# Second summing layer of a graph network: table in two float32r parts, counts widened on the chip, 12 gathered and 40 dense chunks to a turn

## The edit

The table of the second layer is held as two float32r parts (the value cast to float32r, and the rest), instead of three bf16 parts, so that the dense product has 2 matmuls a tile instead of 3. Both operands of such a matmul are float32r, so VectorE copies the bf16 counts, 7 tiles at a time (1680 elements a partition), into a ring of two float32r blocks (`wide`), one copy ahead of TensorE, and the scans of a turn move behind the first copies of the next one. The loads of counts are cut in two. A turn of both layers has 12 gathered and 40 dense chunks in place of 16 and 36, so the dense products have 240 columns in place of 216; the first layer keeps its three bf16 parts. The gathers use three of the four slots.

```diff
-POOL_CH = 16
-DENSE_CH = 36
+POOL_CH = 12
+DENSE_CH = 40
...
-PRODUCTS_AT = (6, 15, 24, 33)
+PRODUCTS_AT = (8, 21, 34)
...
+SPLIT = 4
...
+        halves = sb("halves", [P, 2, TILES, F], F32R)
...
+            wide = lent.enter_context(nc.sbuf_tensor("wide", [P, 2 * TG, DC], F32R))
...
         def unit(s, h, pair):
-            return (h * UNITS + s) % SLOTS, 2 * UNITS // SLOTS * pair + (h * UNITS + s) // SLOTS
+            return s, 2 * pair + h
...
+                        more = k == 1 and not (isinstance(i, int) and i in (0, FT - 1))
+                        if more:
+                            sp.wait_ge(widened, TURNS * (i - 1) + SPLIT)
+                            load_counts(i + 1, 1 - h, 0)
...
-                            sp.wait_ge(applied[k], i)
-                            load_counts(i + 1, 1 - h)
+                        elif more:
+                            sp.wait_ge(widened, TURNS * i)
+                            load_counts(i + 1, 1 - h, 1)
...
-                            wait_alone(pool, turned[k], i * UNITS + s - SLOTS + 1)
+                            wait_alone(pool, turned[k], (i - 1) * UNITS + s + 1)
...
-                        nc.scalar.copy(parts[:, 0, bass.ds(i * TG, TG), :], own[group]).then_inc(part_hi[1], 1)
+                        nc.scalar.copy(halves[:, 0, bass.ds(i * TG, TG), :], own[group]).then_inc(part_hi[1], 1)
...
                     def reuse(i, h, pair, first):
 
-                        pe.wait_ge(counts_here[h], 16 * (pair + 1))
                         pe.wait_ge(parts_done[k], TURNS)
                         wait(pe, scanned[k], 2 * (i - 1))
                         for j in range(DENSE_CH):
                             for a in range(TILES * j // DENSE_CH, TILES * (j + 1) // DENSE_CH):
-                                for q in range(3):
-                                    mm = nc.tensor.matmul(bank_a[:, h, 0:DC], parts[:, q, a, :],
-                                                          counts[h][:, a, :], start=(a == 0 and q == 0),
-                                                          stop=(a == TILES - 1 and q == 2))
+                                b, at = a // TG, a % TG
+                                if at == 0:
+                                    pe.wait_ge(widened, TURNS * i + b + 1)
+                                for q in range(2):
+                                    mm = nc.tensor.matmul(bank_a[:, h, 0:DC], halves[:, q, a, :],
+                                                          wide[:, (h + b) % 2 * TG + at, :], start=(a == 0 and q == 0),
+                                                          stop=(a == TILES - 1 and q == 1))
+                                if at == TG - 1:
+                                    mm.then_inc(block_used, 1)
...
                     def reuse(i, h, pair, first):
-                        if not (isinstance(i, int) and i == FT - 1):
-                            next_window(i + 1, 1 - h)
-                            offsets(i + 1, 1 - h)
-                        scan_gathered(i, h, pair, isinstance(i, int) and i == 0)
-                        scan_dense(i, h)
+                        for b in range(TURNS):
+                            if b in (0, SPLIT):
+                                dve.wait_ge(counts_here[h][b // SPLIT], 16 * (pair + 1))
+                            wait(dve, block_used, TURNS * i + b - 1)
+                            at = (h + b) % 2 * TG
+                            nc.vector.tensor_copy(wide[:, at:at + TG, :], counts[h][:, b * TG:(b + 1) * TG, :])\
+                               .then_inc(widened, 1)
+                            past = not (isinstance(i, int) and i == 0)
+                            if b == 1:
+                                if past:
+                                    scan_gathered(i - 1, 1 - h, pair if h == 1 else pair - 1,
+                                                  isinstance(i, int) and i == 1)
+                                if not (isinstance(i, int) and i == FT - 1):
+                                    next_window(i + 1, 1 - h)
+                                    offsets(i + 1, 1 - h)
+                            if b == 2 and past:
+                                scan_dense(i - 1, 1 - h)
...
-                def part_rest_of(i):
...
+                    nc.vector.tensor_tensor(halves[:, 1, bass.ds(i * TG, TG), :], own[:, bass.ds(i * TG, TG), :],
+                                            halves[:, 0, bass.ds(i * TG, TG), :].bitcast(F32), ALU.subtract)\
                        .then_inc(parts_done[1], 1)
```

More of the change, by code:

```diff
@@ L74 @@
 F32 = mybir.dt.float32
+F32R = mybir.dt.float32r
 BF16 = mybir.dt.bfloat16
@@ L105, in program @@
         words = 9 * EB + 4 * GE + GE + 2 * HEADS + 5 * F
-        second = 3 * TILES * F // 2 + TILES * DC // 2 + 2 * TG * F + 4 * P // 2 + 4 * (CELLS + CELLS % 2) // 2 \
-            + 2 * PC + TC + TG * 6
+        second = 2 * TILES * F + TILES * DC // 2 + 2 * PC + TC
         words = max(words, second)
-        region = sb("region", [P, words])
+        with ExitStack() as lent:
+            region = lent.enter_context(nc.sbuf_tensor("region", [P, words], F32))
+        halves = sb("halves", [P, 2, TILES, F], F32R)
+        sb("region_end", [P, words - 2 * TILES * F])
         xin = sb("xin", [P, TILES, F])
@@ L144, in program @@
         parts = part([P, 3, TILES, F], BF16)
+        rest = part([P, TG, F])
+        hot_low = part([P, 4, P], BF16)
+        hot_cell = part([P, 4, CELLS + CELLS % 2], BF16)
+        assert taken[0] <= 2 * TILES * F
+        taken[0] = 2 * TILES * F
         counts = [part([P, TILES, DC], BF16),
@@ L148, in program @@
                   .rearrange("p (a c) -> p a c", c=DC)]
-        rest = part([P, TG, F])
-        hot_low = part([P, 4, P], BF16)
-        hot_cell = part([P, 4, CELLS + CELLS % 2], BF16)
         hot_off = part([P, 2, POOL_CH, WIN])
         col_m = part([P, 2, TC], BF16)
-        xn = part([P, TG, F])
-        stats = part([P, TG, 6])
         assert taken[0] <= words
@@ L161, in program @@
         mask_row = part([P, GE], BF16)
-        assert taken[0] <= 3 * TILES * F // 2 + TILES * DC // 2
+        xn = part([P, TG, F])
+        stats = part([P, TG, 6])
+        assert taken[0] <= 2 * TILES * F + TILES * DC // 2
         src_t = sb("src_t", [P, EB], U32)
@@ L326, in program @@
         kept = sems("kept", 1)
-        applied = sems("applied", 2)
+        applied = sems("applied", 1)
+        widened = sem("widened")
+        block_used = sem("block_used")
         counts_out = sems("counts_out", 2)
-        counts_here = sems("counts_here", 2)
+        counts_here = [sems(f"counts_here{h}_", 2) for h in range(2)]
         part_hi = sems("part_hi", 2)
-        rest_hi = sems("rest_hi", 2)
-        part_mid = sems("part_mid", 2)
+        rest_hi = sems("rest_hi", 1)
+        part_mid = sems("part_mid", 1)
         parts_done = sems("parts_done", 2)
@@ L530, in _, with load_counts @@
             for k in range(3):
-                def load_counts(i, h):
-                    sp.dma_start(counts[h].rearrange("p a c -> p (a c)"), kept_counts[bass.ds(i * P, P), :])\
-                      .then_inc(counts_here[h], 16)
+                def load_counts(i, h, n):
+                    a, b = ((0, SPLIT * TG), (SPLIT * TG, TILES))[n]
+                    sp.dma_start(counts[h][:, a:b, :].rearrange("p a c -> p (a c)"),
+                                 kept_counts[bass.ds(i * P, P), a * DC:b * DC]).then_inc(counts_here[h][n], 16)
                 def short():
@@ L547, in turn @@
                                          counts[h].rearrange("p a c -> p (a c)")).then_inc(counts_out[h], 16)
-                        elif not (isinstance(i, int) and i in (0, FT - 1)):
-                            sp.wait_ge(applied[k], i)
-                            load_counts(i + 1, 1 - h)
+                        elif more:
+                            sp.wait_ge(widened, TURNS * i)
+                            load_counts(i + 1, 1 - h, 1)
                     def store(i, h):
@@ L566, in short @@
                         sp.wait_ge(applied[k], FT)
-                        load_counts(0, 0)
-                        load_counts(1, 1)
+                        for n in range(4):
+                            load_counts(n // 2, n // 2, n % 2)
                 def general():
@@ L933, in front @@
                     nc.scalar.copy(agg_t[:, :, :], na).then_inc(agg_t_copied, 1)
-                def part_mid_of(i):
-                    act.wait_ge(rest_hi[1], i + 1)
-                    nc.scalar.copy(parts[:, 1, bass.ds(i * TG, TG), :], rest[:, :, :]).then_inc(part_mid[1], 1)
                 def y_mid_of(i):
@@ L946, in back @@
                     if k == 0:
-                        if not (isinstance(i, int) and i == 0):
-                            part_mid_of(i - 1)
                         act.wait_ge(tab_ready, n + 1)
@@ L951, in back @@
                         act.wait_ge(own_done, i + 1)
```

(29 more changed lines are left out.)

## The computation

```python
def _gcn_conv(x, src, dst, W, b):
    h = x @ W.T
    src_a, dst_a = concatenate([src, loop]), concatenate([dst, loop])
    norm = dinv[src_a] * dinv[dst_a]
    msg = h[src_a] * norm[:, None]
    return segment_sum(msg, dst_a, num_segments=n) + b
h = relu(_gcn_conv(x, src, dst, W1, b1))
x = layernorm(x + _gcn_conv(h, src, dst, W2, b2))
...
pooled = relu((x[src] * edge_weight[:, None]) @ pool_w.T + pool_b)
aggregate = maximum(segment_max(pooled, dst), 0)
x = layernorm(x + relu(concatenate([x, aggregate]) @ final_w.T + final_b))
```

## Where the time went without the edit

| what | us |
|---|---|
| median of 3 runs (3625.31 to 3628.32) | 3627.4 |
| the profiled execution's own time | 3624.86 |
| its span in the profile | 3623.1 |
| first summing layer, about | 178 to 904 |
| node steps after it | 904 to 977 |
| second summing layer | 977 to 1601 |

### Profiler output for the unedited kernel

How to read it: one execution, slowest core, us unless ns; L and a number is a source line. 1 busy time by engine, 2 the same in 40 slices (tenths; PEclk the granted TensorE clock), 3 DMA queues, 4 the chain that set the end, 5 groups by cost and what they waited for, 6 DMA issues and landing times.

```text
span 3623.1 us, 79374 instructions
## 1 busy us (share of the span) xinstructions
PE 3141.1 (87%) x22288; PEld 2263.3 (62%) x22288; DVE 2230.1 (62%) x6415; ACT 1317.4 (36%) x3403; POOL 2524.6 (70%) x2661
## 2 busy tenths in 40 slices
PE   3299999999589999976999999999999999999983
PEld 1188888888489898975555555555555555555543
DVE  5688888887500000028677777777777777777767
ACT  5366666665200000004333333333333333333330
POOL 4556666665577777774777777777777777777765
PEclk9999999999699999988999999999999999999995
DMA  7345544554456565652555555555555555555552
GB/s 202 102 161 176 175 166 162 169 175 168 138 184 213 185 215 186 212 157 64 142 146 146 147 145 146 146 148 146 149 144 146 147 145 145 148 144 147 145 136 71
DMA packets 291048, 560.67 MB, mean 155 GB/s; under 512 B 65717, under 2 KB 178610, under 8 KB 282978
## 3 DMA queue, kind: packets, MB, share of 16 engines
q1 hardware_dynamic: 204082, 376.46, 31.3%
q0 software_dynamic: 86832, 182.82, 20.4%
HBM read 344.93 MB, written 214.10 MB: 154 GB/s over the span
## 4 chain that ended last, share of the span: by engine, by line
PE 63%; DMA 10%; issue 9%; POOL 7%; DVE 7%; ACT 3%; DVEq 1%; ACTq 0%; POOLq 0%; SPq 0%
PE bank_d L1166 24%; PE bank_a L1053 12%; PE bank_a L1028 10%; DMA got<-table,idx_win 6%; POOL got L743 6%; PE bank_d L1041 6%; PE bank_c L1075 4%; PE bank_b L1134 3%; PE bank_a L1142 2%; ACT got L901 2%; PE bank_c L1142 2%; DMA region<-dst_rows,head_idx 1%; DVE region L1522 1%; POOL got L735 1%; PE bank_b L1067 1%
## 5 line engine op out<-in xcount | busy, mean ns | idle before, releaser
L743 POOL DMA_INDIRECT got<-table,idx_win x1452 | 1373.1, 946 | 482.2 <-issue 364.2
L1166 PE MATMUL bank_d<-region 128*128 128x512 bf16 x5880 | 1354.6, 384 | 0.0
L743 POOL DMA_INDIRECT got<-table,idx_turn x992 | 944.2, 952 | 462.8 <-issue 330.1
L1166 PEld LDWEIGHTS bank_d<-region 128*128 128x128 bf16 x5880 | 582.8, 99 | 633.5 <-issue 28.0
L1585 DVE TENSOR_SCALAR region<-bank_d 128x512 bf16<-128x512 bf16 x1960 | 704.0, 412 | 54.6 <-PE bank_d L1166 35.8
L901 ACT ACTIVATE got<-got,wgt_t 128x128 f32<-128x128 f32 x1452 | 463.7, 390 | 299.7 <-DMA got<-table,idx_win 298.3
L895 ACT COPY rows<-bank_b 128x512 f32<-128x512 f32 x403 | 235.9, 585 | 832.7 <-PE bank_b L1134 827.7
L1596 DVE TENSOR_TENSOR_SCAN scan<-mask,scan,bank_a 128x512 f32<-128x512 bf16 x241 | 308.1, 1278 | 190.8 <-PE bank_a L1142 190.5
L1522 DVE TENSOR_SCALAR region<-bank_d,cell_t 128x294 bf16<-128x294 bf16 x1116 | 403.0, 361 | 0.0
L1075 PE MATMUL bank_c<-region 128*128 128x294 bf16 x1116 | 328.3, 295 | 60.9 <-DVE region L1522 59.3
L1482 DVE TENSOR_TENSOR_SCAN scan<-region,scan,bank_d 128x96 f32<-128x96 bf16 x60 | 24.8, 414 | 551.3 <-PE bank_d L1041 549.9
(11 more groups left out here) (190 smaller groups left out, 3099.6 us busy)
## 6 DMA issues: line engine op xcount, KB each, us to landing
scan_rows<-rows SPq DMA_DIRECT2D x403, 256.0 KB
mask<-max_mask SPq DMA_DIRECT2D x363, 128.0 KB
kept_counts<-region SPq DMA_DIRECT2D x16, 2646.0 KB
region<-kept_counts SPq DMA_DIRECT2D x16, 2646.0 KB
kept_counts<-xin SPq DMA_DIRECT2D x15, 2646.0 KB
xin<-kept_counts SPq DMA_DIRECT2D x15, 2646.0 KB
got<-table,idx_win POOLq DMA_INDIRECT x1452
got<-table,idx_turn POOLq DMA_INDIRECT x992
```

What stands on the lines that cost most here:

```text
L743: nc.gpsimd.indirect_dma_start(got[:, s, c, :], None, table[k][:, :], bass.IndirectOffsetOnAxis(ap=window[:, c:c + 1], axis=0))\
L1166: a = nc.tensor.matmul(pick_bank, parts[:, n, t, :], hot_src[:, t % HOTS, :], start=(t == 0 and n == 0), stop=(t == TILES - 1 and n == 2))
```

## Timing with the edit

New time over old: 0.9971, so close to no change.

The changed kernel takes 3615.3 us (median of 14 runs, 3607.0 to 3622.73) against 3626.64 us before (14 runs). The ratio is 0.9971, with a 95% interval of 0.9964 to 0.9979: about 10 us faster, a tenth of what was forecast. The profiled execution took 3607.0 us, the fastest of the 14, so the spans differ by a little more (3605.2 against 3623.1 us).

A forecast was written before the change was run, and what follows sets the result against it. GpSimd's gathers, with VectorE's widening close behind, were to bound the second layer at 15 to 16 us a turn: about 140 us less there, 35 us more in the first layer, near -105 us, so 3522 us, range 3455 to 3630 us.

The forecast's parts named there:

- The direction: Whole kernel: faster than before, given 0.74; same 0.02, slower 0.24.
- the sum: Whole kernel: about 140 us less in the second summing layer and 35 us more in the first, near -105 us.
- the second layer: Second summing layer: a turn takes 15 to 16 us instead of 20.0 us, about 140 us less.
- With 12 gathers GpSimd needs 15.0 us a turn: Second summing layer: gathers follow each other every 1.25 us, 0.94 us work and 0.30 us issue; 16 took 20.0 us.
- The float32r matmuls: Second summing layer, TensorE: 98 matmuls of 240 columns take some 11 us a turn, with three products about 14 us.
- The risk that was named: Second layer: float32r at two cycles a column, 98 matmuls 20 us, turn 23 us, kernel near 3750 us; slower overall 0.24.
- VectorE's own time: Second summing layer: seven widening copies up to 2.0 us each, 14 us a turn at most, plus about 1.5 us scans.
- The first layer: First summing layer, TensorE: more columns 1.5 us, builds 0.5 us, one product less 0.9 us; about 1.1 us a turn, 35 us.

The follow-up runs named there:

- the slower copies on VectorE: The changed kernel with VectorE's widening copies walked column by column over the tiles (stride 240), same data: 3800.36 us (one run).

## Afterwards

### Why the prediction was wrong

The direction was right and the size wrong: forecast was 3522 us, 105 us less; measured was 3615.3 us, 10 us less by the ratio. The measured time lies inside the stated range (3455 to 3630 us), but through the width of the range and not through the sum: the second layer gained 62 us where 140 us were forecast.

- **The gathers of the second layer.** The step that failed is "With 12 gathers GpSimd needs 15.0 us a turn". It took the gather's 0.94 us and 0.30 us of issue as fixed. VectorE's new copies, which widen the counts to float32r, lengthen it to 1.193 us on average, so 12 gathers need 18 us, and the layer lasted 562 us where about 480 us were forecast. This is the main cause: with the copies on ScalarE and all else as changed, the gather took 0.944 us, the layer 477 us and the kernel 3525.44 us. That this is within 4 us of the forecast is in part luck: the first layer cost 53 us there instead of 35, and the second gained 147 us instead of 140. The prediction counted VectorE's and GpSimd's work side by side, and asked only whether each fits into the turn.
- **The sign was in the trace of before.** In its node steps gathers run beside VectorE's work. This is the timeline there, in the order of start (start, length, engine, line, what):

```profile
928.56 1.90 DVE L1708 SCALAR_TENSOR_TENSOR res<-bank_b,dinv,bias 128x128 f32<-128x128 f32 x7 [1.37 <-DMA table<-tab]
929.56 0.95 POOL L735 DMA_INDIRECT got<-col_rows,node_win  x1 [0.30 <-issue]
...
931.87 1.08 DVE L1684 TENSOR_TENSOR region<-region 128x896 bf16<-128x896 f32 x1
...
932.10 1.68 POOL L735 DMA_INDIRECT got<-col_rows,node_win  x1 [0.30 <-issue]
932.87 1.92 DVE L1658 SCALAR_TENSOR_TENSOR agg<-got,has,own 128x128 f32<-128x128 f32 x7
934.08 1.53 POOL L735 DMA_INDIRECT got<-col_rows,node_win  x1 [0.30 <-issue]
...
948.61 1.93 DVE L1658 SCALAR_TENSOR_TENSOR agg<-got,has,own 128x128 f32<-128x128 f32 x7 [1.11 <-DMA got<-col_rows,node_win]
948.63 0.94 POOL L735 DMA_INDIRECT got<-col_rows,node_win  x1 [0.30 <-issue]
```

  Beside operations that read a PSUM bank (`bank_b`) the gather takes 0.95 us; two gathers that start during operations whose two tensors both lie in SBUF take 1.68 and 1.53 us. Not every such gather is longer: the one at 948.63 starts beside the same seven short operations (L1658) as the one at 934.08 and takes 0.94 us. The six gathers that start during a long one (128x896, two tensors in SBUF) between 926 and 956 us all end 0.82 us after it and take 0.98 to 1.68 us. The first layer hid the effect: there VectorE is busy four fifths of the time but builds its one-hots from PSUM, and the gathers take 0.943 us (window 208 to 904):

```profile
L743 POOL DMA_INDIRECT got<-table,idx_turn x452 | 426.3, 943 | 238.9 <-issue 132.2 <-PE bank_d L1041 106.4 <-DVE idx_turn L1451 0.3
L1522 DVE TENSOR_SCALAR region<-bank_d,cell_t 128x294 bf16<-128x294 bf16 x1042 | 376.3, 361 | 0.0
```

  The Trainium skill, page "SBUF — State Buffer", section "Who interferes with whom", states that VectorE and GpSimd share a pair of SBUF ports, that a copy or cast of VectorE in a two-port mode contends with GpSimd for it, the one that issues first having it for the whole instruction, that a VectorE instruction with two inputs in SBUF contends with a GpSimd instruction that reads SBUF, and that ScalarE's ports are not shared. The trace agrees on the engines: 1.193 us beside VectorE's copies, 0.944 us beside ScalarE's, 1.53 and 1.68 us beside the two-input operations; in which mode the copies ran no row shows. On the order of issue it differs: a gather that started 0.14 us before a copy was held up all the same and took 1.30 us. So that the shared ports are the reason is the page's account; the runs show the hold-up and which engine causes it.
- **The float32r matmuls.** Forecast was that the 98 float32r matmuls of a turn take some 11 us and, with the products, 14 us. The chain of waits shows 32 matmuls in 3.73 us, 0.117 us each, 11.4 us for 98: right. The risk that was named, two cycles a column (20 us for 98), did not come. It was read from float32 matmuls at 5 and 71 us, 1.8 ns a column at a low clock. The profile has no low clock on record there (1.00 from 60 to 80 us), though float32 matmuls of 128 columns took 0.46 us on average up to 71 us and 0.28 us in the third layer.
- **VectorE's own time.** Forecast was up to 14 us a turn for the seven copies that widen the counts; they took 7 x 1.06 = 7.4 us. The rate was taken from a subtract of two float32 tensors, and a copy ran almost twice as fast. The error cost nothing, since VectorE waited for TensorE anyway; it would have mattered had the widening been the limit.
- **The first layer.** Forecast was that it takes 35 us longer with the 240 columns of the new split; measured were 49 us (726 to 775 us), and nearly the same with the split alone (776 us). The columns, builds and the saved product were counted; the clock was not. In stretches of 100 us of the changed kernel (bounds, length, busy time of PE, PEld, DVE, ACT and POOL with counts, granted clock, DMA share, GB/s):

```profile
380.00:480.00 100.00, 94.49 (x860) 78.62 (x858) 84.21 (x337) 68.24 (x169) 45.40 (x49) 1.00 0.46 162
...
580.00:680.00 100.00, 94.74 (x836) 78.10 (x834) 82.61 (x330) 66.70 (x165) 45.27 (x48) 0.97 0.45 162
```

  At a granted clock of 0.97, a mean over stretches at 2.4 and 1.2 GHz, TensorE did 836 matmuls in 100 us where it did 860 at 1.00. Five of the seven stretches from 180 to 880 us stood at 0.97; before, five of seven stood at 1.00, and their means are 0.979 and 0.990. Over 743 us that is some 8 us, and by the two rows of the whole layer (0.98 against 1.00) up to 15 us: more than half of the missing 14 us. This is worked out from rows; no run changed the clock alone.
- **What the two parts of the change were worth.** The split alone, with bf16 parts and no copies, gave 3615.23 us and float32r with its copies alone, with 16 gathers, 3707.4 us (one run) against 3623.74 us before: one is 8 us faster, the other 84 us slower, and together they gave what the split alone gives. Float32r frees TensorE, which the split had made the limit, but the copies that it needs delay GpSimd by 3 us a turn, to the same 18.1 us.

### What to carry to other kernels

When work is added to an idle VectorE beside gathers that GpSimd issues, price the gathers anew: look in the trace for gathers that already run beside VectorE operations on SBUF, and compare their length with the others. Here the idle ScalarE was the place for such a copy, although each took 1.6 us there instead of 1.06 us. And split a change that both unloads one engine and loads another: the kernel with either half alone shows which half pays.

### What the runs showed of the hardware

- Beside one copy of VectorE a gather fared by the order in time. In the second layer of the changed kernel 125 gathers saw a copy start in their first 0.49 us, and each ended 0.12 to 0.13 us after the copy. In 33 the copy started 0.52 us or later: these kept 0.94 to 0.95 us, and the copies took up to 1.28 us. Of the 45 that started inside a copy nearly all ended 0.81 to 0.82 us after it.
- A float32r matmul took 0.115 us with 216 columns and 0.116 us with 240, by the timeline's weight loads: 24 in 2.76 us with the old split, 32 in 3.71 us with the new. The columns did not set its time, whereas the bf16 matmul went from 93 to 103 ns over the same step.
- TensorE's granted clock fell after a wait. In the chain of the changed kernel:

```profile
1254.70 3.73 PE bank_a L1062 x32
1258.43 1.29 issue
...
1260.75 5.77 PE bank_a L1062 x36
```

  After the wait of 1.29 us comes a product of gathered rows. Before the wait a float32r matmul takes 0.117 us at a granted clock of 1.00 (2.4 GHz); in the row behind it 0.160 us on average, at 0.70, a mean over stretches at 2.4 and 1.2 GHz. The mean clock of the second layer was 0.99 where TensorE hardly waited (copies on ScalarE, or bf16 parts), 0.89 in the changed kernel, 0.84 with the slower copies on VectorE, and 0.75 with float32r and 16 gathers. The turn was longest with the slower copies (24.1 us, against 23.0 us with 16 gathers), so the length of the waits alone does not order these clocks. A late gather can so slow TensorE as well, here on an engine that then had time; no run changed the clock alone.
- The same VectorE copy took 1.06 us in the order of memory and 1.82 us column by column over the tiles.
